# An attention recommender on one core: the order of the values and keys products in the steps of layers 0 and 1

### What does this kernel compute?

```python
e = emb_table[ids]                                  # 2048 x 24 x 128
att = e
for l in range(3):
    Q = (att @ Wq[l]).reshape(B, F, H, dh)          # H = 2, dh = 64
    K = (att @ Wk[l]).reshape(B, F, H, dh)
    V = (att @ Wv[l]).reshape(B, F, H, dh)
    scores = jnp.einsum('bfhd,bghd->bhfg', Q, K)
    probs = jax.nn.softmax(scores, axis=-1)
    out = jnp.einsum('bhfg,bghd->bfhd', probs, V).reshape(B, F, E)
    att = out + att
att_out = att.reshape(B, F * E) @ final_w
h = jax.nn.relu(e.reshape(B, F * E) @ W1 + b1)
h = jax.nn.relu(h @ W2 + b2)
return jax.nn.sigmoid(att_out + jax.nn.sigmoid(h @ W3 + b3))
```

### What was edited?

In steps of layers 0 and 1, TensorE does the first values half, then both keys products, then the second values half. The first half waits for the input itself, in the words in which ScalarE's high part waits for it, and no longer stands behind the wait for the low part. ScalarE's copies follow the new order; in layer 1 the copy of the first values half stands before the copy of the first keys and so before the exponentials. Steps of layer 2 have no values product and are as before.

```diff
@@ values_product
-                elif k % L == 1:
-                    i0, k0 = back(i, k, 1)
-                    if there(i0, k0):
-                        pe.wait_ge(marks_copied, count(i0, k0) * 2)
+                elif k % L == 1 and there(*back(i, k, 1)):
+                    pe.wait_ge(marks_copied, count(*back(i, k, 1)) * 2)
                 else:
                     earlier = full_before(i, k)
                     if earlier:
                         pe.wait_ge(values_copied[at(earlier[1])[0]], count(*earlier) * 2)
+                if part == 0:
+                    if lay == 0:
+                        pe.wait_ge(e_copied, i * NSET + 2 * p + 2)
+                    else:
+                        pe.wait_ge(att_done[lay - 1], count(i, k))
@@ step of TensorE
                 if there(i, k):
+                    if lay != LASTL:
+                        values_product(i, k, 0)
                     pe.wait_ge(low_done[lay], count(i, k))
                     keys_product(i, k, 0)
-                    if lay != LASTL:
-                        values_product(i, k, 0)
                     keys_product(i, k, 1)
                     if lay != LASTL:
                         values_product(i, k, 1)
@@ step of ScalarE
                 if k % L == 1 and there(i, k):
+                    copy_values(i, k, 0)
                     copy_keys(i, k, 0)
                 if there(i1, k1):
                     exponentials(i1, k1)
...
                 if k % L != 1 and there(i, k):
+                    if lay != LASTL:
+                        copy_values(i, k, 0)
                     copy_keys(i, k, 0)
                 if there(i, k):
-                    if lay != LASTL:
-                        copy_values(i, k, 0)
                     copy_keys(i, k, 1)
```

### Where does the old version spend its time?

The page is one execution under the profiler, slowest core; times in us unless marked ns, Lnnn a source line. Parts: engine busy times, 40 slices in busy tenths (PEclk is TensorE's granted clock), DMA queues, the critical chain, the costliest instruction groups (busy, mean ns, idle before and its releaser), DMA issues.

```text
span 1213.0 us, 62174 instructions
## 1 busy us (share of the span) xinstructions
PE 1157.3 (95%) x26847; PEld 1058.3 (87%) x26847; DVE 895.9 (74%) x1629; ACT 891.6 (73%) x1459; POOL 393.1 (32%) x424
## 2 busy tenths in 40 slices
PE   2689999999999999999999999999999999999985
PEld 2589989999999999999999999999999999999974
DVE  2357777788778778877877887787788778778864
ACT  2467777877877787787778778777877877787753
POOL 4624324323332432333243233334323332332000
PEclk9799999999999999999999999999999999999998
DMA  2112212211211221121122112112211211221110
GB/s 64 54 48 59 57 43 56 56 43 52 61 48 49 55 56 43 52 61 50 48 54 56 43 52 61 47 48 56 56 43 52 61 48 48 56 56 43 26 29 10
DMA packets 42685, 60.64 MB, mean 50 GB/s; under 512 B 18432, under 2 KB 20120, under 8 KB 42652
## 3 DMA queue, kind: packets, MB, share of 16 engines
q1 hardware_dynamic: 30364, 34.96, 11.3%
q0 software_dynamic: 12288, 25.19, 7.8%
HBM read 26.53 MB, written 0.01 MB: 22 GB/s over the span
## 4 chain that ended last, share of the span: by engine, by line
PE 93%; DVE 3%; issue 2%; DMA 1%; SPq 0%; POOL 0%; ACT 0%; DVEq 0%; POOLq 0%
PE keys_ps L430 35%; PE values_ps L450 19%; PE scores_ps L386 13%; PE out_ps L372 8%; PE out_ps L365 6%; PE out_ps L465 4%; PE values_ps L410 3%; PE values_ps L422 2%; PE out_ps L402 2%; DMA blocks<-probsT 1%; SPq L291 0%; DVE low L755 0%; POOL rows L322 0%; DVE probsT L774 0%; DVE row_max L725 0%
## 5 line engine op out<-in xcount | busy, mean ns | idle before, releaser
L322 POOL DMA_INDIRECT rows<-in_L_rec_emb_table_dram,ids_now x384 | 366.9, 955 | 650.5 <-PE out_ps L465 550.5
L624 ACT COPY keys<-keys_ps 128x768 f32<-128x768 f32 x384 | 306.9, 799 | 143.4 <-PE keys_ps L430 141.6
L450 PE MATMUL values_ps<-wv_sb,input 128*128 128x128 f32 x2048 | 277.8, 279 | 0.4 <-ACT values L600 0.4
L450 PEld LDWEIGHTS values_ps<-wv_sb,input 128*128 128x128 f32 x2048 | 262.6, 192 | 11.1 <-ACT values L600 11.1
L725 DVE TENSOR_REDUCE row_max<-scores_ps 128x16 f32<-128x384 f32 x192 | 106.5, 555 | 192.3 <-PE scores_ps L386 192.3
L430 PE MATMUL keys_ps<-high,mT_high 128*128 128x384 f32 x768 | 229.6, 380 | 13.7 <-DVE low L755 13.7
L430 PE MATMUL keys_ps<-low,mT_high 128*128 128x384 f32 x768 | 198.5, 340 | 0.3 <-issue 0.3
L430 PE MATMUL keys_ps<-high,mT_low 128*128 128x384 f32 x768 | 198.6, 340 | 0.0
L755 DVE TENSOR_TENSOR low<-input,high 128x768 fp32r<-128x768 f32 x192 | 178.4, 930 | 6.0 <-ACT high L591 6.0
L636 ACT ACTIVATE probs<-centred 128x384 f32<-128x384 f32 x192 | 101.0, 526 | 101.6 <-DVE centred L730 101.6
L386 PE MATMUL scores_ps<-keys,input 128*32 128x48 f32 x12288 | 170.8, 208 | 0.0
(11 more groups left out here) (91 smaller groups left out, 1068.6 us busy)
## 6 DMA issues: line engine op xcount, KB each, us to landing
blocks<-probsT SPq DMA_DIRECT2D x512, 64.0 KB
rows<-in_L_rec_emb_table_dram,ids_now POOLq DMA_INDIRECT x384, 2.5
w_sb<-in_L_rec_W_dram SPq DMA_DIRECT2D x1, 384.0 KB
x_int<-in_r_x_dram SPq DMA_DIRECT2D x1, 192.0 KB, 2.6
wq_sb<-in_L_rec_Wq_dram SPq DMA_DIRECT2D x1, 192.0 KB
wk_sb<-in_L_rec_Wk_dram SPq DMA_DIRECT2D x1, 192.0 KB
wv_sb<-in_L_rec_Wv_dram SPq DMA_DIRECT2D x1, 192.0 KB
cst<-consts_dram SPq DMA_DIRECT2D x1, 145.5 KB, 2.8
```

Source lines behind the costliest of these rows:

```text
L322: nc.gpsimd.indirect_dma_start(out=rows[:, s * GPS + k, :], out_offset=None, in_=emb_table, in_offset=bass.IndirectOffsetOnAxis(ap=ids_now ...
L450: last = nc.tensor.matmul(values_ps[:, (jt % TV) * E:(jt % TV + 1) * E], inputs[lay][:, p, jt * QB:(jt + 1) * QB, :].rearrange("p b f -> p ...
L624: nc.scalar.copy(keys[:, h, :, :].rearrange("p b f -> p (b f)").rearrange("p (c n) -> p c n", c=2), keys_ps[:, h, :, 0:HALF]).then_inc(key ...
```

### How fast was the old version?

| | |
|---|---|
| time, median of 3 | 1217.41 us (1216.84 to 1217.72) |
| the profiled execution's own time | 1214.83 us |
| its span in the trace | 1213.0 us |
| granted TensorE clock, mean share of full speed | 0.988 |
| TensorE matmul busy | 1157.3 us (95%) |
| TensorE weight load busy | 1058.3 us (87%) |
| VectorE busy | 895.9 us (74%) |
| ScalarE busy | 891.6 us (73%) |
| GpSimd busy | 393.1 us (32%) |
| share of TensorE in the chain that ended last | 93% |

### Did it help?

About level: a run takes 0.28% more time than it did.

The changed kernel is slower: 1220.16 us (median of 20, 1217.92 to 1223.65) against 1217.49 us (median of 20), ratio 1.0028 with a 95% interval of 1.0018 to 1.0038. That is about 3.4 us. The profiled execution took 1218.08 us, with a span of 1216.3 us at a granted clock of 0.989 (before: 1213.0 us at 0.988), so the spans differ by 3.3 us, and the mean granted clock doesn't explain it.

What follows compares the result with a forecast made beforehand. TensorE, busy 1157.3 of 1213.0 us, was taken to bound the kernel; exchange of starts and layer 1 stop counted zero, the fill 1.5 us, so 1217.4 less 1.5 is about 1216. Predicted 1215.5 us, range 1206 to 1224 us.

Steps and rivals of the forecast that it cites:

- The exchange of starts on TensorE: Each of 128 steps: 0.09 us saved where keys follow keys, 0.11 us paid for values behind scores; nothing to within 0.1 us.
- a third of a group: TensorE's stretch where the change acts, put at about 6 us and called a third of a group of 64 samples.
- The sum of 128 steps: The exchange of starts, 0.09 less 0.11 us a step, times 128 steps: counted as nothing.
- The stop of the second values half: Layer 1: stop of about 0.2 us for ScalarE goes, but scores wait for the second keys copy; counted zero.
- The fill: Filling of the pipeline: first values product fits into a 4.07 us wait for VectorE's low part, worth some 1.5 us once.
- an earlier wait of this kind: Filling of the pipeline: a low-part wait followed by a longer one that swallows its gain; nothing counted.
- The lateness of VectorE: No term of its own; ScalarE's second keys copy in layer 1 some 0.07 us later, counted zero, 4.5 us at worst.
- My strongest case against the forecast: Layer 1: exponentials 0.8 us later push second keys copy 0.2 us in 64 steps, VectorE behind: about 1228 us; slower 0.24.

### Why was the prediction wrong?

The forecast was 1215.5 us, a gain of 1.9 us. Measured was 1220.16 against 1217.49 us, a loss of 2.7 us by the medians and 3.4 us by the ratio. The range of 1206 to 1224 us held it; the direction was wrong. That it came as near as it did is in part luck: the filling gained 4.1 us, of which I had counted 1.5, and the groups lost 5.6 us, which I had at nothing.

**The main cause.** The change puts ScalarE's copy of the first values half and, with the keys now 0.9 us later, a wait for the keys product ahead of the exponentials in each layer 1 step. The exponentials start 1.72 us after the centring begins instead of 0.80 us (medians of the layer 1 steps), and for part of that time ScalarE stands idle although they are ready, 0.47 us in one step read. VectorE's in-order chain behind them (sums, marks, low part, next row maximum, centring, transpose) is late, and TensorE pays for it one to three steps on. Swapping nothing but these ScalarE instructions, exponentials ahead of the first keys copy, took the changed kernel from 1.0028 to 0.9924 of the time before, 1209.2 us, and a group of 64 samples from 35.57 to 35.17 us (before the change 35.35 us). So the order on TensorE is not what costs. The reverse trial agrees: in the old order of the products, putting the copy of the first values half ahead of the exponentials, with TensorE's program untouched, cost 11.7 us.

**The exchange of starts on TensorE: right.** I counted 0.09 us saved where keys follow keys and 0.11 us paid where values follow scores. The three products between the first start and the second values half took 3.10 us before and 3.09 us after, and the layer 1 step of the first half 4.214 and 4.217 us. One handover between kinds of work was taken from the middle and one put at the head. (The prediction calls the stretch of about 6 us a third of a group; a group of 35.35 us has six steps, so it is a sixth. The sum of 128 steps isn't touched by it.)

**The stop of the second values half: right.** I counted nothing for it, as the scores wait for the second keys copy anyway. It disappeared (6.3 us of waits in 600 us), and the scores waited for that copy instead (6.4 us grew to 16.1 us). With the exponentials ahead of the first keys copy the stop's end does pay: the layer 1 steps then take 4.14 to 4.16 us.

**The fill: right for the step I named, wrong for the one before.** I gave 1.5 us for the first values half going ahead of one wait for the low part; that step became 1.58 us shorter. I held that the gain at an earlier wait of this kind would be swallowed by a longer wait behind it. It was not: that wait was for work that follows the scores, the scores came 0.84 us earlier, and the product behind the wait 1.12 us earlier. Another 0.9 us came in a step in which TensorE got its higher clock back sooner, which I hadn't in the sum. The first mark product came 3.8 us earlier in all, and with the early start taken back it came 3.85 us later again. With the exponentials first, where TensorE was at the lower clock for 17.1 us of the fill as before and not for 10.2 us, it came only 1.7 us earlier than before.

**The lateness of VectorE: the step that failed.** I counted ScalarE's part as zero, at worst as 0.07 us on the second keys copy in 64 steps of layer 1, and went on to "what is left is the filling of the pipeline". That copy was delayed by just 0.08 us (it starts 0.63 instead of 0.55 us behind the start of the last keys pair) and the scores behind it by 0.02 us, so the sum looked at the wrong path. My strongest case against the forecast did name later exponentials and VectorE behind them, but at 0.8 us (they came 0.9 us later by the medians, 1.2 us in the step read) and priced as 0.2 us on that same copy, with nothing of its own for VectorE. The exponentials feed VectorE, and VectorE had little to spare: with the first values product put back behind the wait for the low part, TensorE stood 0.64 us in each group for it and the kernel took 1235.2 us. In the changed kernel the lateness shows as 0.056 us at the end of a layer 0 step, 0.060 us ahead of an out product and 0.183 us in the scores behind it, less 0.131 us given back at the dense product: 0.21 us a group, 5.6 us in the steady part, against 4.1 us gained until then. The draining took another 1.7 us, in part at a lower clock, of which no cause is shown. That VectorE was busy for only 74% of the span, and that TensorE waited for it nowhere in the middle of the run, said nothing of how late it could come.

**What stays open.** The 0.060 us ahead of the out product come by way of the blocks' transfer: TensorE's sequencer leaves the waits of this product 0.435 us after the transfer's last packet and 0.44 us after the gathered rows' copies, which it follows by 0.04 us where they hold it. Late row copies were also tried: 0.44 us more on them moved nothing. That the 0.183 us in the scores come from the sequencer's small lead (0.11 us against 0.51 us or more wherever the scores are not slow) fits every trace but was not tried alone. And moving TensorE's code by 11 idle instructions made the kernel before 0.27% slower with the same groups; 1.7 of these 3.3 us are the instructions' own time, so some 1.6 us (0.3 to 2.9) are left for the place of the code, and a part of the 3.4 us of the change may be such a difference, of either sign.

### What carries over to other kernels?

When one engine is busy for 95% of a kernel, a reordering of its own work may give it nothing, as the exchange of starts did here; ask what the other engines' queues must do to follow it. Before placing a copy ahead of an operation that another engine waits for, look up when that operation is ready and follow the chain until it comes back to the bounding engine, even three steps later: the right place here was worth 9 to 11 us, three times the change's own effect. A zero in the table of waits is not slack; to know the slack, put the consumer back in front of the wait and see how long it stops. And when instructions are added as filler, take their own time off before the rest is read as an effect of the code's place.

### What did the runs show of the hardware?

Idle instructions at the head of TensorE's program took 0.153 us each: 85, 96 and 107 of them put its first matmul at 13.92, 15.61 and 17.30 us. Eleven more made the kernel before 0.27% slower (3.3 us, of which they take 1.7 us themselves), and eleven fewer in the changed kernel went with a ratio of 1.0015 instead of 1.0028. In neither did a group of the steady part change by more than 0.03 us; the other differences sit in the fill, the draining and a half group in the middle of the run (17.99, 18.01, 17.96 and 17.61 us in four kernels where its neighbours take 17.23 to 17.31 us). The Trainium skill, "Runtime: NRT & Kernel Launch", section "Instruction fetch mechanics", says that crossing a block of instructions is mostly hidden; for the groups of the steady part these traces agree as far as they go, since moving the code by eleven instructions left the groups as they were, and no run shows what a crossing costs.

At the full clock the values product took 1.05 us behind keys and 1.16 us behind scores or an out product, and the first pair of keys 0.59 to 0.62 us behind other work and 0.51 us behind keys. At the lower clock (1.2 GHz, granted for some microseconds at a time while the pipeline filled and drained) a pair of keys behind keys took 0.84 us and the values product about 1.9 us. The transfer of the blocks had at least 4.03 us between the end of VectorE's transpose and the product that waited for it; its last packet ended 3.60 us after the transpose in the steady part, and the waiting sequencer went on 0.43 us after that packet.
